# Piecewise waits for the down products, and the first x1 attention tile among the last of them

## The chip, the cores and the metric

One core of a Trainium2 chip runs one program. The metric is the device time of one execution in microseconds (us), as the median of several. A profiled execution gives the trace: start and duration of each engine's instructions, the waits and the transfers. TensorE has two clock levels, 1.2 and 2.4 GHz; the profile shows the granted clock as a share of the higher one.

## The reference, cut to what matters

Two layers on x of 32 sequences of 32 tokens, 512 wide: cross attention, attention, feed-forward, each on a layernorm and added to x. Layer 0 has a triangular solve in its attention and a gated feed-forward with weights rounded to fp8; layer 1 has ordinary attention with a position bias and a feed-forward of one product with sign weights.

```python
x = x + _L0_xattn_ref(_layernorm(x), ctx_512, ...)      # stage x0
x = x + _L0_attn_ref(_layernorm(x), ...)                # stage a0
# stage f0, weights through float8_e4m3, inner width 1536:
#   gate = silu((n @ gate_w) * gate_scale); up = (n @ up_w) * up_scale
#   x = x + ((gate * up) @ down_w) * down_scale
x = x + _L0_ffn_ref(_layernorm(x), ...)
x = x + _L1_xattn_ref(_layernorm(x), ctx_512, ...)      # stage x1, 16 heads of 32, causal
x = x + _L1_attn_ref(_layernorm(x), ...)                # stage a1
x = x + _L1_ffn_ref(_layernorm(x), ...)                 # stage f1
```

## The kernel before, in words

The 1024 tokens are eight tiles of 128 rows (four sequences each), and x stays on the chip in `xres`. Six stages x0, a0, f0, x1, a1, f1 each go over the eight tiles; tile t of stage s has the number g = 8 s + t, so f0 is 16 to 23 and x1 is 24 to 31. Every engine has its own list of instructions, written out by hand, and waits on semaphores. Products run at full precision by halves: an operand is split into a rounded part (`hi`, ScalarE) and the rest (`lo`, VectorE), and `mm3` adds hi hi, hi lo and lo hi.

The attention stages run in slots: `slot(g)` on each engine does the attention of tile g, the output projection of tile g-1, the projections of tile g+1 and the layernorm of later tiles. TensorE's order in a slot is `score(g)` (128 products of 32x32, line 1226), q of g+1, the transpose of tile g-1's output, k and v of g+1, a layernorm transpose, `attend(g)` (128 small products), output projection of g-1. VectorE's is the normalisation of tile g-1's output (line 881), softmax shift (768 to 771), layernorm statistics, transpose of the probabilities (911), splits and sums, then weight splits by `prepare`, the transposes of q and k of g+1 (803, 819), the split of tile g+2's input (755), and the residual of g-1 (862). `score(g+1)` waits for those transposes (`qk_ready`), `attend(g)` for the transposed probabilities (`p_ready`).

f0 runs in four chunks of two tiles. For each of twelve pieces m of the inner width `gate_up` makes 16 products, ScalarE takes the Silu, VectorE multiplies (`fused`), and the result is split into `fuse` (hi on ScalarE, line 657; lo on VectorE, line 1051, `fuse_ready`). After the twelve pieces come two layernorm transposes for the next chunk (line 1126) and then the 24 down products of each tile (line 1459). A single wait stands ahead of them:

```python
if i == 0:
    pe.wait_ge(fuse_ready, MT * (c + 1))
```

VectorE scales each tile's result and adds it to x (1069, 1070). In chunk 0 the last feed-forward weights are still being converted, a quarter per piece (line 699).

Weights come through two staging buffers `raw` and stay in 14 slots of memory. `load_unit(j)` on SyncE's queue loads unit j once unit j-2 has been split (`w_ready`). `prepare` splits a unit (ScalarE line 487, VectorE line 726; `sign` by lines 732 and 733), at the places of `PREPARE_AT`: x1kv at the end of f0, x1o in slot 23 (which has no attention), a1q to a1o in slots 24 to 27, sign in 28. The mean of the sign weights (`ALPHA_AT`) takes four large products after slot 29.

Of the kernel before, what the change touches and what calls it, by code (L numbers as in the profile page):

```python
# [45 lines left out]
def shape_constants():  # L46
# [24 lines left out]
         ("x1q", SPLIT, (8, 9)), ("x1kv", SPLIT, (10,)), ("x1o", SPLIT, (11, 12)),  # L71
         ("a1q", SPLIT, (0, 1)), ("a1k", SPLIT, (2, 3)), ("a1v", SPLIT, (4, 5)), ("a1o", SPLIT, (6, 7)),
# [5 lines left out]
SIGN_AT, ALPHA_AT = 28, 29  # L78
PREPARE_AT = {1: ["a0q"], 2: ["a0k"], 3: ["a0v"], 4: ["a0o"],
              ("f0", 1): ["x1q"], ("f0", 3): ["x1kv"], 23: ["x1o"],  # L80
              24: ["a1q"], 25: ["a1k"], 26: ["a1v"], 27: ["a1o"], SIGN_AT: ["sign"]}
# [46 lines left out]
def build(nc, x, ctxT, consts, w, vec, out):  # L128

    with ExitStack() as es:  # L130
# [18 lines left out]
        neg_half = sb("neg_half", [P, 1])  # L149
        scale_bc = sb("scale_bc", [P, H])  # L150
# [98 lines left out]
        RUN1, RUN2 = range(-3, 2 * TILES + 1), range(3 * TILES - 1, LAST_SLOT + 1)  # L249
# [71 lines left out]
        def slots_free(eng, name):  # L321
# [8 lines left out]
            elif name == "up2":  # L330
                eng.wait_ge(score_mm, 2 * TILES)
            elif name in ("x1kv", "x1o"):
                eng.wait_ge(down_mm, TILES)
            elif stage == "a1" or name == "sign":
                eng.wait_ge(gu_mm, MT * TILES // CHUNK)
                eng.wait_ge(down_mm, TILES)
# [122 lines left out]
        def _(act):  # L459
# [139 lines left out]
            def slot(g):  # L599
                if g != SIGN_AT:  # L600
                    for name in PREPARE_AT.get(g, ()):
                        prepare(name)
                if is_attn(g):
                    exponentials(g)
                split_o(g - 1)
# [33 lines left out]
            for c in range(TILES // CHUNK):  # L639
                for m in range(MT + 1):  # L640
                    n = c * MT + m
                    if m == 3:
                        for g in f0_normalised(c):
                            normalise(g)
                    if m < MT:
# [20 lines left out]
                for name in PREPARE_AT.get(("f0", c), ()):  # L666
                    prepare(name)
            for g in RUN2:
# [4 lines left out]
        def _(dve):  # L673
# [189 lines left out]

            def take_a(g):
# [104 lines left out]
            def slot(g):  # L969
# [22 lines left out]
                for name in PREPARE_AT.get(g, ()):  # L992
                    prepare(name)
# [11 lines left out]
                if g != 2 * TILES:  # L1005
                    residual(g - 1)

# [24 lines left out]
            for c in range(TILES // CHUNK):  # L1032
                for m in range(MT + 1):
                    n = c * MT + m
                    if m == 2:
                        if c == 0:
                            residual(2 * TILES - 1)
                        for g in f0_normalised(c):
                            ln_stats(g)
                    if m < MT:  # L1040
# [25 lines left out]
                for i in range(CHUNK):  # L1066
                    g = 2 * TILES + CHUNK * c + i
                    dve.wait_ge(down_mm, CHUNK * c + i + 1)
                    step(nc.vector.tensor_tensor(k_sb[:], ps[:, B_S + i, :], scale_bc[:], ALU.mult))
                    nc.vector.tensor_tensor(xres[:, g % TILES, :], xres[:, g % TILES, :], k_sb[:],  # L1070
                                            ALU.add).then_inc(x_new, 1)
                    dve.wait_ge(x_new, g + 1)
                for name in PREPARE_AT.get(("f0", c), ()):
                    prepare(name)
            dve.wait_ge(a1_vec_loaded, 48)
# [8 lines left out]
        def _(pe):  # L1084
# [147 lines left out]
            def score(g):  # L1232
# [3 lines left out]
                if a == 2 * TILES:  # L1236
                    pe.wait_ge(x_new, 3 * TILES)
# [138 lines left out]
            def slot(g):  # L1376
                if is_attn(g):
# [10 lines left out]
                if is_attn(g) and not attends_late(g):  # L1388
# [41 lines left out]

            ln_transpose(0)
# [10 lines left out]
            for c in range(TILES // CHUNK):  # L1442
# [4 lines left out]
                for i in range(CHUNK):  # L1447
                    n = CHUNK * c + i
                    if c == 0:
                        pe.wait_ge(u_done, 2 * TILES)  # L1450
                    else:
                        pe.wait_ge(x_new, 2 * TILES + n - 1)
                    if i == 0:
                        pe.wait_ge(fuse_ready, MT * (c + 1))
                    for m in range(MT):
                        unit = UNIT["down" + str(m // 4)]
                        pe.wait_ge(w_ready, unit + 1)
                        for j in range(2):
                            last = nc.tensor.matmul(ps[:, B_S + i, :], fuse[:, j, m, P * i:P * (i + 1)],  # L1459
                                                    weight(UNITS[unit][2][0], m % 4), start=(m == 0 and j == 0),  # L1460
# [64 lines left out]
```

## Time and profile before

| what | us |
|---|---|
| median of three runs (lowest, highest) | 772.94 (770.21, 775.3) |
| the profiled execution, its own time | 774.88 |
| span of the profiled execution, first to last instruction | 773.0 |
| TensorE products busy in the span | 706.8 |
| VectorE, ScalarE, GpSimd busy | 552.0, 279.3, 102.9 |
| mean granted TensorE clock | 0.971 |

Busy times of the engines overlap. TensorE's products are pipelined, so the duration of one is longer than the pitch from one to the next. "<-issue" behind an idle time means that the engine waited for nothing that the profile shows.

### The profile page before, as it was taken

Reading aid. Unit: us, or ns where it says so; the run is one execution under the profiler, and the core shown is the slowest. Engines: PE = TensorE matmul, PEld = TensorE weight load, DVE = VectorE, ACT = ScalarE, POOL = GpSimd, SP = SyncE. Lnnn points to the kernel's source line nnn. Section 1 sums busy time; section 2 is a strip of 40 time slices with the busy share of each in tenths; the row PEclk is TensorE's granted clock in tenths of the full one; section 3 lists DMA queues with packets and bytes.
Section 4 is the critical chain, followed back from the end, with each engine's and each line's share of the span. In section 5 each row is a group of like instructions: output and inputs, shape, how many; then the busy total and the mean of one; then the engine's idle time right before and its main releaser. Section 6 shows DMA issues by size and latency. Waiting matters only on the chain.

```text
span 773.0 us, 33975 instructions
## 1 busy us (share of the span) xinstructions
PE 706.8 (91%) x15594; PEld 587.1 (76%) x15594; DVE 552.0 (71%) x1039; ACT 279.3 (36%) x502; POOL 102.9 (13%) x191
## 2 busy tenths in 40 slices
PE   7899988989999999878979999987999999999965
PEld 6787867767777777767969898966887888877854
DVE  5898746877888787775855453546997777877763
ACT  4542242434534524442844241523432211122121
POOL 3210121121021010100001010111010101211121
PEclk9999999999999999989999999997999999999988
DMA  8333000010101010101120030022310000000001
GB/s 295 106 117 116 3 6 3 7 58 5 58 4 59 3 59 4 59 3 58 56 83 1 1 123 1 1 81 92 101 29 3 3 4 3 3 17 16 15 16 55
DMA packets 16654, 33.32 MB, mean 43 GB/s; under 512 B 2048, under 2 KB 2176, under 8 KB 16512
## 3 DMA queue, kind: packets, MB, share of 16 engines
q1 hardware_dynamic: 15856, 29.95, 11.6%
q8 instruction: 123, 2.02, 1.1%
q0 software_dynamic: 512, 1.05, 0.7%
q14 instruction: 19, 0.16, 0.1%
q10 hardware_dynamic: 144, 0.15, 0.1%
HBM read 29.05 MB, written 2.10 MB: 40 GB/s over the span
## 4 chain that ended last, share of the span: by engine, by line
PE 74%; DVE 11%; issue 9%; ACT 2%; POOL 1%; DMA 1%; SPq 0%; DVEq 0%; ACTq 0%; POOLq 0%
PE ps L1226 15%; PE ps L1092 12%; PE ps L1096 11%; PE ps L1425 11%; PE ps L1094 10%; PE ps L1459 6%; PE ps L1126 3%; PE ps L1247 2%; PE ps L1216 2%; PE ps L1288 1%; DVE stats L749 1%; DMA xres<-x 1%; DVE row_max L770 1%; DVE sc L768 1%; PE ps L1257 1%
## 5 line engine op out<-in xcount | busy, mean ns | idle before, releaser
L1092 PE MATMUL ps<-wt,a_hi 128*128 128x512 f32 x252 | 107.2, 425 | 0.3 <-issue 0.2
L1096 PE MATMUL ps<-wt,a_lo 128*128 128x512 f32 x252 | 102.4, 406 | 0.1
L1094 PE MATMUL ps<-wt,a_hi 128*128 128x512 f32 x252 | 101.7, 403 | 0.3 <-issue 0.3
L1226 PEld LDWEIGHTS ps<-solve 32*32 32x32 f32 x5120 | 72.1, 108 | 30.5 <-issue 21.5
L1226 PE MATMUL ps<-solve 32*32 32x64 f32 (+1 forms) x5120 | 79.5, 215 | 16.1 <-issue 6.0
L434 POOL TENSOR_SCALAR norm<-mean_var 128x1 f32<-128x1 f32 x48 | 13.8, 288 | 582.3 <-DVE mean_var L750 581.7
L1425 PE MATMUL ps<-a_hi,wt 128*128 128x256 f32 x320 | 77.0, 284 | 1.8 <-issue 1.8
L1425 PE MATMUL ps<-a_lo,wt 128*128 128x256 f32 x320 | 76.7, 281 | 0.0
L523 ACT ACTIVATE ex<-sc 128x512 f32<-128x512 f32 x32 | 20.2, 632 | 149.7 <-DVE sc L771 149.7
L1425 PEld LDWEIGHTS ps<-a_hi,wt 128*128 128x128 f32 x320 | 61.3, 192 | 2.1 <-issue 1.9
L503 ACT ACTIVATE xn<-xres,norm 128x512 f32<-128x512 f32 x48 | 39.0, 814 | 61.7 <-POOL norm L440 61.7
L1425 PEld LDWEIGHTS ps<-a_lo,wt 128*128 128x128 f32 x320 | 60.9, 190 | 0.2
L1092 PE MATMUL ps<-wt,o_hi 128*128 128x512 f32 x128 | 56.4, 441 | 2.6 <-issue 2.5
L1092 PEld LDWEIGHTS ps<-wt,a_hi 128*128 128x128 f32 x252 | 48.9, 194 | 12.7 <-issue 2.0
L1096 PEld LDWEIGHTS ps<-wt,a_lo 128*128 128x128 f32 x252 | 48.6, 193 | 11.9 <-issue 0.5
L1094 PEld LDWEIGHTS ps<-wt,a_hi 128*128 128x128 f32 x252 | 49.0, 195 | 9.5
L1096 PE MATMUL ps<-wt,o_lo 128*128 128x512 f32 x128 | 53.3, 416 | 0.0
L1459 PE MATMUL ps<-wt 128*128 128x512 f32 x192 | 46.2, 401 | 7.7 <-issue 7.7
L1094 PE MATMUL ps<-wt,o_hi 128*128 128x512 f32 x128 | 52.2, 408 | 0.0
L510 ACT ACTIVATE a_hi<-ps 128x512 fp32r<-128x512 f32 x48 | 28.0, 590 | 66.2 <-PE ps L1126 66.2
L1459 PEld LDWEIGHTS ps<-wt 128*128 128x128 f32 x192 | 37.0, 194 | 16.2 <-issue 8.5
L1045 DVE SCALAR_TENSOR_TENSOR sc<-ps,gu_scale,ex 128x256 f32<-128x256 f32 x48 | 23.2, 484 | 33.5 <-ACT ex L649 32.7
(132 smaller groups left out, 1440.2 us busy)
## 6 DMA issues: line engine op xcount, KB each, us to landing
raw<-gate_w SPq DMA_DIRECT2D x3, 1024.0 KB, 5.3
raw<-up_w SPq DMA_DIRECT2D x3, 1024.0 KB, 5.3
raw<-down_w SPq DMA_DIRECT2D x3, 1024.0 KB, 5.4
raw<-a_wqkv SPq DMA_DIRECT2D x3, 1024.0 KB, 5.2
raw<-x_wo SPq DMA_DIRECT2D x2, 1024.0 KB, 6.7
raw<-a_wo SPq DMA_DIRECT2D x2, 1024.0 KB, 5.5
out<-xres SPq DMA_DIRECT2D x8, 256.0 KB, 2.0
xres<-x SPq DMA_DIRECT2D x1, 1280.0 KB, 11.3
```

Source lines behind the costliest of these rows:

```text
L503: nc.scalar.activation(xn[:, i % 2, :], xres[:, g % TILES, :], ACT.Identity, scale=norm[:, i % 2, 1:2], bias=norm[:, i % 2, 2:3]).then_inc ...
L510: nc.scalar.activation(a_hi[:, i % 2, :, :], ps[:, ln_bank(g), :].rearrange("p (k t) -> p k t", k=KT), ACT.Copy).then_inc(a_hi_ready, 1)
L523: nc.scalar.activation(ex[:, 0, :], sc[:, 0, :], ACT.Exp).then_inc(exp_done, 1)
L1045: nc.vector.scalar_tensor_tensor(out=sc[:, m % 2, 0:CHUNK * P], in0=ps[:, GU_BANKS[n % 4], CHUNK * P:2 * CHUNK * P], scalar=gu_scale[:, 1, ...
L1092: nc.tensor.matmul(dst, hi(k), w_hi_of(k), start=(k == 0), stop=False)
L1094: nc.tensor.matmul(dst, hi(k), w_lo_of(k), start=False, stop=False)
L1096: last = nc.tensor.matmul(dst, lo(k), w_hi_of(k), start=False, stop=(k == nk - 1))
L1126: last = nc.tensor.transpose(ps[:, ln_bank(g), P * k:P * (k + 1)], xn[:, i % 2, P * k:P * (k + 1)], ident)
L1216: last = nc.tensor.matmul(ps[:, sign_bank(g), :], part[:, i % 2, k, :], weight(UNITS[UNIT["sign"]][2][0], k), start=(k == 0 and j == 0), s ...
L1226: last = nc.tensor.matmul(dst(h, rows), lhs(h, rows), rhs(h, rows), start=True, stop=True)
L1425: last = nc.tensor.matmul(ps[:, bank, CHUNK * P * half:CHUNK * P * (half + 1)], slot_mem(UNITS[unit][2][0])[:, col0:col0 + P], part[:, :, ...
L1459: last = nc.tensor.matmul(ps[:, B_S + i, :], fuse[:, j, m, P * i:P * (i + 1)], weight(UNITS[unit][2][0], m % 4), start=(m == 0 and j == 0) ...
```

## The change

- f0: `down(c, i, ms)` makes the down products of some pieces of a tile and waits for each piece by itself. In chunk 0, pieces 0 to 7 of both tiles come first, then pieces 8 to 11 of both.
- The second tile of the last chunk (tile 23) has its products cut: q, k and v of tile 24, four pieces, `score(24)`, eight pieces, `attend(24)`. Slot 23 is gone, and slot 24 has neither score nor attend of its own. VectorE's residuals of tiles 22 and 23 move accordingly (`f0_residual`).
- x1kv is split inside the last chunk, into the memory of gate0, and x1o in slot 24. a1q to a1o and sign are split one slot later; on VectorE these splits move from ahead of the q and k transposes to the end of the slot. a1q gets other memory.
- ScalarE computes one Exp of a constant at the end of f0, ahead of the first softmax.

```diff
-         ("x1q", SPLIT, (8, 9)), ("x1kv", SPLIT, (10,)), ("x1o", SPLIT, (11, 12)),
-         ("a1q", SPLIT, (0, 1)), ("a1k", SPLIT, (2, 3)), ("a1v", SPLIT, (4, 5)), ("a1o", SPLIT, (6, 7)),
+         ("x1q", SPLIT, (8, 9)), ("x1kv", SPLIT, (0,)), ("x1o", SPLIT, (11, 12)),
+         ("a1q", SPLIT, (1, 10)), ("a1k", SPLIT, (2, 3)), ("a1v", SPLIT, (4, 5)), ("a1o", SPLIT, (6, 7)),
          ("sign", SIGN, (13,))]
...
-SIGN_AT, ALPHA_AT = 28, 29
+SIGN_AT, ALPHA_AT = 29, 30
 PREPARE_AT = {1: ["a0q"], 2: ["a0k"], 3: ["a0v"], 4: ["a0o"],
-              ("f0", 1): ["x1q"], ("f0", 3): ["x1kv"], 23: ["x1o"],
-              24: ["a1q"], 25: ["a1k"], 26: ["a1v"], 27: ["a1o"], SIGN_AT: ["sign"]}
+              ("f0", 1): ["x1q"], 24: ["x1o"],
+              25: ["a1q"], 26: ["a1k"], 27: ["a1v"], 28: ["a1o"], SIGN_AT: ["sign"]}
+KV_IN_F0 = 5
...
-        RUN1, RUN2 = range(-3, 2 * TILES + 1), range(3 * TILES - 1, LAST_SLOT + 1)
+        RUN1, RUN2 = range(-3, 2 * TILES + 1), range(3 * TILES, LAST_SLOT + 1)
+        LAST_CHUNK = TILES // CHUNK - 1
...
-            elif name in ("x1kv", "x1o"):
+            elif name == "x1kv":
+                eng.wait_ge(gu_mm, MT * (TILES // CHUNK - 1) + KT)
+            elif name == "x1o":
                 eng.wait_ge(down_mm, TILES)
             elif stage == "a1" or name == "sign":
                 eng.wait_ge(gu_mm, MT * TILES // CHUNK)
...
             def slot(g):
-                if g != SIGN_AT:
+                if g not in (3 * TILES, SIGN_AT):
                     for name in PREPARE_AT.get(g, ()):
                         prepare(name)
                 if is_attn(g):
                     exponentials(g)
+                if g == 3 * TILES:
+                    prepare("x1o")
                 split_o(g - 1)
...
+                    if (c, m) == (LAST_CHUNK, KV_IN_F0):
+                        prepare("x1kv")
...
+            nc.scalar.activation(exp_table[:], neg_half[:], ACT.Exp)
+            normalise(3 * TILES + CHUNK)
+            take_v(3 * TILES)
             for g in RUN2:
                 slot(g)
...
+            def f0_residual(g):
+
+                dve.wait_ge(down_mm, g - 2 * TILES + 1)
+                step(nc.vector.tensor_tensor(k_sb[:], ps[:, B_S + g % CHUNK, :], scale_bc[:], ALU.mult))
+                nc.vector.tensor_tensor(xres[:, g % TILES, :], xres[:, g % TILES, :], k_sb[:],
+                                        ALU.add).then_inc(x_new, 1)
+                dve.wait_ge(x_new, g + 1)
...
                 if is_attn(g):
                     sum_p()
-                for name in PREPARE_AT.get(g, ()):
-                    prepare(name)
+                if g == 3 * TILES:
+                    f0_residual(g - 1)
                 rotate_q(g + 1)
                 take_q(g + 1)
...
                 if g != 2 * TILES:
                     residual(g - 1)
+                for name in PREPARE_AT.get(g, ()):
+                    prepare(name)
...
+                    if (c, m) == (LAST_CHUNK, KV_IN_F0):
+                        prepare("x1kv")
...
+                if c < LAST_CHUNK:
+                    for i in range(CHUNK):
+                        f0_residual(2 * TILES + CHUNK * c + i)
                 for name in PREPARE_AT.get(("f0", c), ()):
                     prepare(name)
+            ln_stats(3 * TILES + CHUNK)
+            f0_residual(3 * TILES - 2)
+            take_q(3 * TILES)
+            take_k(3 * TILES)
             dve.wait_ge(a1_vec_loaded, 48)
             for g in RUN2:
                 slot(g)
...
-                    pe.wait_ge(x_new, 3 * TILES)
+                    pe.wait_ge(x_new, 3 * TILES - 1)
...
             def slot(g):
-                if is_attn(g):
+                if is_attn(g) and g != 3 * TILES:
                     score(g)
                 issue(q_project(g + 1))
...
-                if is_attn(g) and not attends_late(g):
+                if is_attn(g) and not attends_late(g) and g != 3 * TILES:
                     attend(g)
...
+            def down(c, i, ms):
+
+                for m in ms:
+                    unit = UNIT["down" + str(m // KT)]
+                    pe.wait_ge(w_ready, unit + 1)
+                    if i == 0:
+                        pe.wait_ge(fuse_ready, MT * c + m + 1)
+                    for j in range(2):
+                        last = nc.tensor.matmul(ps[:, B_S + i, :], fuse[:, j, m, P * i:P * (i + 1)],
+                                                weight(UNITS[unit][2][0], m % KT), start=(m == 0 and j == 0),
+                                                stop=(m == MT - 1 and j == 1))
+                if ms[-1] == MT - 1:
+                    last.then_inc(down_mm, 1)
...
-                for i in range(CHUNK):
-                    n = CHUNK * c + i
-                    if c == 0:
-                        pe.wait_ge(u_done, 2 * TILES)
-                    else:
-                        pe.wait_ge(x_new, 2 * TILES + n - 1)
-                    if i == 0:
-                        pe.wait_ge(fuse_ready, MT * (c + 1))
-                    for m in range(MT):
-                        unit = UNIT["down" + str(m // 4)]
-                        pe.wait_ge(w_ready, unit + 1)
-                        for j in range(2):
-                            last = nc.tensor.matmul(ps[:, B_S + i, :], fuse[:, j, m, P * i:P * (i + 1)],
-                                                    weight(UNITS[unit][2][0], m % 4), start=(m == 0 and j == 0),
-                                                    stop=(m == MT - 1 and j == 1))
-                    last.then_inc(down_mm, 1)
+                if c == 0:
+                    pe.wait_ge(u_done, 2 * TILES)
+                    for ms in (range(2 * KT), range(2 * KT, MT)):
+                        for i in range(CHUNK):
+                            down(c, i, ms)
+                else:
+                    for i in range(CHUNK):
+                        pe.wait_ge(x_new, 2 * TILES + CHUNK * c + i - 1)
+                        if c < LAST_CHUNK or i == 0:
+                            down(c, i, range(MT))
+            first = 3 * TILES
+            issue(q_project(first))
+            issue(k_project(first))
+            issue(v_project(first))
+            down(LAST_CHUNK, 1, range(KT))
+            score(first)
+            down(LAST_CHUNK, 1, range(KT, MT))
+            attend(first)
             for g in RUN2:
                 slot(g)
```

## Rows read from the trace of the kernel before

**Rows 1.** The page's head.

```profile
span 773.0 us, 33975 instructions
```

**Rows 2.** Chain that ended last, f0: start us, us, engine, tile and line.

```profile
389.13 4.19 issue
393.32 12.72 PE ps L1459 x48
...
466.07 11.16 PE ps L1459 x48
...
500.52 1.16 issue
```

**Rows 3.** Timeline of VectorE at the end of the first and last chunk: start, duration.

```profile
389.55 0.41 DVE L1051 TENSOR_TENSOR wt<-sc,wt 128x256 fp32r<-128x256 f32 x1
...
394.31 0.69 DVE L699 SCALAR_TENSOR_TENSOR wt<-raw,fp 128x512 fp32r<-128x512 f32 x1 [0.49 <-ACT raw L473]
...
500.59 0.99 DVE L1051 TENSOR_TENSOR wt<-sc,wt 128x256 fp32r<-128x256 f32 x2
```

**Rows 4.** Stretches: busy of PE, PEld, DVE, ACT, POOL; PEclk, DMA.

```profile
520.00:526.00 6.00, 5.93 (x138) 5.00 (x139) 3.84 (x8) 4.41 (x4) 1.30 (x3) 0.50 0.57 201
...
535.00:540.00 5.00, 5.00 (x81) 4.07 (x70) 3.47 (x6) 0.63 (x1) 0.80 (x2) 0.50 0.01 3
```

**Rows 5.** Timeline of the head of x1, all engines.

```profile
516.38 2.26 DVE L726 TENSOR_TENSOR wt<-raw,wt 128x2048 fp32r<-128x2048 f32 x1
...
520.07 1.93 PE L1226 MATMUL ps<-kT,qT 32*32 32x32 f32 x128 [2.66 <-DVE kT L819]
...
528.79 1.29 PE L1226 MATMUL ps<-v_sb,pT 32*32 32x32 f32 x128
...
528.85 0.37 SPq L371 DMA_DIRECT2D raw<-a_wqkv  x1
...
530.25 0.59 PE L1226 MATMUL ps<-kT,qT 32*32 32x32 f32 x45 [0.17 <-DVE kT L819]
...
534.59 1.38 PE L1226 MATMUL ps<-kT,qT 32*32 32x32 f32 x83 [3.75 <-issue]
```

**Rows 6.** DMA queues (packets, MB, share), and DMA issues (KB, us to landing).

```profile
q8 instruction: 123, 2.02, 1.1%
...
raw<-a_wqkv SPq DMA_DIRECT2D x3, 1024.0 KB, 5.2
```

**Rows 7.** Timeline, the x1 slots 26 to 29, TensorE and VectorE.

```profile
547.28 1.29 PE L1226 MATMUL ps<-kT,qT 32*32 32x32 f32 x128
...
558.25 1.29 PE L1226 MATMUL ps<-kT,qT 32*32 32x32 f32 x128
...
564.73 1.29 PE L1226 MATMUL ps<-v_sb,pT 32*32 32x32 f32 x128
...
565.24 2.29 DVE L726 TENSOR_TENSOR wt<-raw,wt 128x2048 fp32r<-128x2048 f32 x1
...
567.45 0.71 DVE L803 STREAM_TRANSPOSE qT<-ps 128x512 f32<-128x512 f32 x1
...
568.62 0.40 PE L1096 MATMUL ps<-wt,o_lo 128*128 128x512 f32 x1
568.97 1.29 PE L1226 MATMUL ps<-kT,qT 32*32 32x32 f32 x128
...
579.88 1.29 PE L1226 MATMUL ps<-kT,qT 32*32 32x32 f32 x128
```

**Rows 8.** Timeline of slot 30, which has no weight split.

```profile
595.13 1.29 PE L1226 MATMUL ps<-kT,qT 32*32 32x32 f32 x128
...
596.46 0.69 DVE L768 SCALAR_TENSOR_TENSOR sc<-ps,cst 128x512 f32<-128x512 f32 x1
...
599.34 0.69 DVE L911 STREAM_TRANSPOSE pT<-ex 128x512 f32<-128x512 f32 x1
...
601.61 1.29 PE L1226 MATMUL ps<-v_sb,pT 32*32 32x32 f32 x128
```

More of the change, by code:

```diff
@@ L149, in build @@
         neg_half = sb("neg_half", [P, 1])
+        exp_table = sb("exp_table", [P, 1])
         scale_bc = sb("scale_bc", [P, H])
@@ L1065, in _ @@
                     split_a(g)
-                for i in range(CHUNK):
[L1067 to L1072, printed above, removed]
+                if c < LAST_CHUNK:
+                    for i in range(CHUNK):
+                        f0_residual(2 * TILES + CHUNK * c + i)
                 for name in PREPARE_AT.get(("f0", c), ()):
                     prepare(name)
+            ln_stats(3 * TILES + CHUNK)
+            f0_residual(3 * TILES - 2)
+            take_q(3 * TILES)
+            take_k(3 * TILES)
             dve.wait_ge(a1_vec_loaded, 48)
@@ L1446, in _ @@
                     ln_transpose(2 * TILES + CHUNK * (c + 1) + i)
-                for i in range(CHUNK):
-                    n = CHUNK * c + i
-                    if c == 0:
-                        pe.wait_ge(u_done, 2 * TILES)
-                    else:
-                        pe.wait_ge(x_new, 2 * TILES + n - 1)
-                    if i == 0:
-                        pe.wait_ge(fuse_ready, MT * (c + 1))
-                    for m in range(MT):
-                        unit = UNIT["down" + str(m // 4)]
-                        pe.wait_ge(w_ready, unit + 1)
-                        for j in range(2):
-                            last = nc.tensor.matmul(ps[:, B_S + i, :], fuse[:, j, m, P * i:P * (i + 1)],
-                                                    weight(UNITS[unit][2][0], m % 4), start=(m == 0 and j == 0),
-                                                    stop=(m == MT - 1 and j == 1))
-                    last.then_inc(down_mm, 1)
+                if c == 0:
[16 more added lines that the diff above has]
+            attend(first)
             for g in RUN2:
```

## The prediction, made before the result was known

> **What bounds the kernel now.** I read the page first: TensorE is busy for most of a span of 773.0 us [rows 1], so time comes off where TensorE stands still or runs slowly. Which places those are is read from the chain that ended last, from the feed-forward stage f0 on [rows 2]. There the chain is TensorE throughout, with one hole per chunk of two tiles, always in front of the 48 down products: 4.19 us in the first chunk and 1.16 us in each of the other three. After the long hole the same 48 products take 12.72 us, against 11.16 us in a later chunk.
>
> Next is the timeline at those holes [rows 3]. Before its first down product TensorE waits for all twelve pieces of `fuse`. In the first chunk the tenth piece is begun at 389.55, when TensorE has been free since 389.13: nine pieces lie ready and unused. In the last chunk only two pieces (500.59 to 501.58) are missing when TensorE comes free at 500.52.
>
> Third is the head of x1, by the granted clock of its stretches [rows 4] and in order of time [rows 5]. TensorE begins `score(24)` at 520.07 after 2.66 us of idling: VectorE has a weight split of 2.26 us (`x1o`) ahead of the transposes that score needs. From 520 to 526 the granted clock is 0.50, the 1.2 GHz level. Then `attend(24)` at 528.79 and `score(25)` at 530.25 stand back to back. The score stops after 45 of its 128 products and goes on at 534.59, 3.75 us later, and from 535 to 540 the clock is 0.50 again. Beside the stop lies a weight load issued at 528.85, and such a load lands in 5.2 us [rows 6], at about 534.1.
>
> Last are the following x1 slots [rows 7], begun by a score at 547.28, 558.25, 568.97 and 579.88: 10.97, 10.72 and 10.91 us. 10.72 is my full-rate slot.
>
> **The change, part by part.**
>
> *Down products of chunk 0.* They start as soon as the transposes end (389.13), pieces 0 to 7 of both tiles first: 32 products at 11.16/48 = 0.2325 us are 7.44 us. Pieces 8 to 11 start at 396.6. Their last weight quarter is written from 394.31 to 395.00 [rows 3], 1.6 us earlier, so nothing waits. The hole goes, 4.19 us, and with it the slow products, 12.72 - 11.16 = 1.56. Sum 5.75 us. If the 1.6 us of cover were gone, the rest of the hole would reappear at piece 8.
>
> *Down products of chunks 1 to 3.* Piece 10 is reached after 20 products, 4.65 us, while the last piece is 1.1 us late. Three holes of 1.16 go. The extra waits (one per piece) are on TensorE alone and already satisfied when reached, apart from those few. The third of these holes is counted in the head below; here stand 2 x 1.16 = 2.32 us.
>
> *x1kv splits in chunk 3.* It moves from behind the down products into step 5 of the chunk, on ScalarE and VectorE. Its half-size split is about half of 2.26 us [rows 5], 1.1 us, on each. What is queued behind it is the Silu and the multiplication of that step, which free a bank for TensorE. The chain of that stage is TensorE's alone [rows 2], so both engines have time over, and TensorE has four banks to work ahead in: I price it at 0. With no cover it would be 2.2 us. It also frees the staging buffer early, so the `a1q` load goes out inside f0 and no longer in the head.
>
> *The head of x1,* counted from the end of the last chunk's transposes (500.52 before) to the start of `score(26)` (547.28): 46.76 us before. After it I lay the work end to end. 24 down products, 5.58. 18 products for q, k, v of tile 24, 4.19 (9.77). Eight down products, 1.86 (11.63), which is longer than the two VectorE transposes. `score(24)`, 1.25 (12.88; 1.29 busy, overlapping its neighbours a little). 16 down products, 3.72 (16.60). In the meantime VectorE's chain from score to the transposed probabilities is 1.35 for the score, 2.88 from the shift's start to the transpose's (596.46 to 599.34, [rows 8]) and 0.7 for that transpose: ready at 16.6 to 16.8, so `attend(24)` waits 0.2 at most, ends at 18.05. The load of the Exp table moves to an idle ScalarE; it was beside VectorE's shift before and cost nothing (0). 18 products for tile 25 and a transpose, 4.72 (22.77). `score(25)` to 24.0. Its follower needs tile 26's split, which takes three operations of ScalarE and VectorE behind that transpose, each about as long as a VectorE pass of 0.69 [rows 8], 1.9 us in all: 0.7 of waiting (24.7). Here the `x1o` split stands on VectorE, 2.2 us, and behind it in the queue the normalisation of tile 24 and the shift of tile 25: probabilities ready at about 31.1. TensorE reaches `attend(25)` at 29.9 (score to attend is 6.48 in the slot of [rows 8]; less the score's 1.25, 5.2). It waits 1.25. With attend and the output projection, 4.24 (564.73 to 568.97, [rows 7]), `score(26)` starts at 35.4. Gain 46.76 - 35.4 = 11.35 us. The stop of 3.75 us is gone in this count, since attend and score no longer adjoin and no load is in flight at either; so are the two slow stretches.
>
> *One rule against the weave.* The products of `down` and of `score` differ in tile shape (128x128 and 32x32), and a score starts 0.35 us behind the last full product (568.62 to 568.97, [rows 7]), against a pitch of 0.23. The Trainium skill, page TensorEngine Tiling, section Key Properties, says that a change of tiling mode drains the engine. The weave adds two such changes; by that rule the head would be some 0.2 us longer (an estimate from that 0.1). The trace bears the rule out in kind.
>
> *Splits at the slots' ends.* `a1q`, `a1k`, `a1v`, `a1o` and `sign` move a slot later on both engines, and on VectorE from ahead of the q and k transposes to behind the residual. What is queued behind them now is the next slot's normalisation and softmax shift, for which TensorE waits at `attend`. The undisturbed slot shows the room [rows 8]: score at 595.13, probabilities transposed from 599.34 to 600.03 (4.9 after the score), attend at 601.61 (6.48). Room 1.57 us. A split takes 2.21 (565.24 to 567.45, [rows 7]), so attend comes 0.65 late in slots 26 to 29. In slot 30 the sign's two operations, 2.4 us, give 0.85. Together 3.45 us. Where they stand now they cost the excess over 10.72: 0.25 + 0 + 0.19 = 0.44. Net loss 3.0 us. The ends: 0 if the room is wider than I read it, 4 x 2.21 + 2.41 = 11.25 if there is none. I take 3.45, since it is read from a slot that differs in nothing else. ScalarE's halves and the five output-side waits stay covered by a whole slot. The loads of these units go out about 3.2 us into a slot, with no score right behind them.
>
> **Sum.** 5.75 + 2.32 + 11.35 - 3.0 = 16.4 us. The profiled execution took 774.88 us, 1.9 above the median of 772.94: that gives 758.5 on its own base and 756.5 on the median's. I state 757.5.
>
> **Rivals.**
>
> *The splits cost nothing at the slots' ends.* For it: in an undisturbed slot VectorE has to wait for the output projection before it can do the residual. Against it: that waiting lies ahead of the residual, the split behind it. 757.5 - 3.45 = 754.0.
>
> *The splits are fully exposed.* For it: VectorE's list of a slot plus a split is about as long as TensorE's, so lateness may not drain. Against it: 1.57 us of room. 757.5 + 11.25 - 3.45 = 765.3.
>
> *The stop comes back once.* 3.75 us and the slow stretch behind it (5 us at half clock lose at most 2.5; I take 2.0) are 5.75: 763.3. For it: loads still go out in four or five slots. Against it: loads also go out in the next slots, whose scores are unbroken [rows 7]; only where 256 small products stood in a row did one stop. I read it as TensorE's instructions arriving late behind the load; the page has an instruction queue of 123 packets, 2.02 MB [rows 6]. The Trainium skill, page Runtime: NRT & Kernel Launch, section Instruction fetch mechanics, says the stream comes in blocks of 256 instructions and that crossing a block is mostly hidden. By that rule the stop has another cause and may stay wherever score(25) goes, which is this rival's time. The row speaks against it: the stop ends as the load lands.
>
> *Not what it says.* A piece's wait could bind after all, at the `down2` weights (1.6 us of margin) or at the probabilities of tile 24, and the clock falls again: chunk 0's 5.75 would be lost, 763.2.
>
> *Slower.* Every load now leaves 3.2 us into a slot and is in flight to 8.4, across `attend` at 7.1, 256 instructions. If each of the four loads of slots 25 to 28 stopped attend as score(25) was stopped, with the slow stretch after it, 4 x 5.75 = 23 us would be added: 780.5. It decides from the third stop on (3 x 5.75 = 17.3 against 16.4). Against it: a refill has about 2 us before each load.
>
> **How the numbers follow.** Chances: forecast 0.52 (753 to 761 by itself, the runs' scatter of 2.5 us and the head's small waits), splits free 0.14, stop back 0.15, splits exposed 0.08, not what it says 0.07, slower 0.04. The range takes in the free splits less the scatter, 752, and the returned stop and the exposed splits, 765.5. A measurement of this kernel tells about 1%, 7.7 us, from no change: faster than 765.2 holds the forecast, the free splits, the stop, most of the failed weave and a part of the exposed splits, 0.88. Within 1% 0.08, slower 0.04.
>
> **What would show it.** Right: no TensorE idling above 0.3 us before a down product, all 192 of them at one pitch; `score(24)` between down products at full clock; no idling of over 2 us and no 0.50 stretch in the head; score to score about 11.4 us in slots 26 to 29, with attend waiting 0.6 to 0.9 for the transposed probabilities. Wrong: a stop inside a run of small products beside a weight load, a 0.50 stretch after one, slots of 10.7 (splits free) or 13 (exposed), or a hole at piece 8 of chunk 0.

## The result, and the profile after

| | median of its runs, us | profiled execution, us | its span, us |
|---|---|---|---|
| before | 771.79 (767.35 to 779.42, 20 runs) | 774.88 | 773.0 |
| after | 767.63 (760.28 to 773.97, 20 runs) | 765.39 | 763.2 |

The ratio is 0.9953, 95% interval 0.9932 to 0.9974: 4.2 us off instead of the forecast 16.4, and 2.1 us beyond the upper end of the range, 765.5. The two profiled executions differ by 9.5 us, since before's stands 3.1 us above its median and after's 2.2 us below. So the traces are compared stage by stage first, and the medians carry the verdict.

**Stage f0.** One row answers [rows 2], the group of down products on the page of the profile after: its last column is the idle time ahead of the group.

```profile
L1463 PE MATMUL ps<-wt 128*128 128x512 f32 x192 | 45.2, 393 | 0.0
```

No down product waits, and the 48 of chunk 0 follow each other in 11.18 us.

```profile
389.72 11.18 PE L1463 MATMUL ps<-wt 128*128 128x512 f32 x48
```

From the first gate and up product to the end of the last chunk's transposes, f0 took 141.81 us before (358.71 to 500.52) and 132.65 after (360.35 to 493.00): 9.2 us off, where 5.75 + 2.32 = 8.1 were forecast. Of these, 1.05 us fall ahead of the first down product (30.42 before, 29.37 after); from there on 8.1 came off.

**The head of x1.** TensorE in order of time, for [rows 5]: start, duration, and in brackets the idling ahead with what ended it.

```profile
493.00 5.74 PE L1463 MATMUL ps<-wt 128*128 128x512 f32 x24
...
504.71 1.29 PE L1250 MATMUL ps<-kT,qT 32*32 32x32 f32 x128
...
509.78 1.29 PE L1250 MATMUL ps<-v_sb,pT 32*32 32x32 f32 x128
...
523.83 1.24 PE L1250 MATMUL ps<-v_sb,pT 32*32 32x32 f32 x123 [0.91 <-DVE pT L931]
526.47 0.25 PE L1250 MATMUL ps<-v_sb,pT 32*32 32x32 f32 x5 [1.41 <-issue]
...
531.23 1.29 PE L1250 MATMUL ps<-kT,qT 32*32 32x32 f32 x128
```

`score(24)` runs between the down products in 1.29 us (1.93 before), `attend(24)` and `attend(25)` stand as forecast, the latter with its wait for the probabilities (0.91 against 1.25). Then comes what the forecast did not have: after 123 of 128 products of `attend(25)` TensorE stands still for 1.41 us with nothing to wait for. Behind it the granted clock is 0.50 (the value ahead of the last two), the 1.2 GHz level, as in [rows 4]:

```profile
528.00:530.00 2.00, 2.00 (x6) 1.61 (x5) 0.00 (x0) 0.34 (x1) 0.00 (x0) 0.50 0.00 0
```

The head takes 531.23 - 493.00 = 38.2 us: 46.76 before, 35.4 forecast.

**Slots 26 to 31.** The scores of slots 26 to 31 start at 531.23, 542.55, 553.88, 568.95, 580.27 and 596.33 [rows 7]. Undisturbed slots are 11.32 us, with `attend` waiting 0.57 for the probabilities. Slot 28 is 15.07, and its `attend` shows why, a second stop, after 126 products, with half clock behind it:

```profile
538.36 1.29 PE L1250 MATMUL ps<-v_sb,pT 32*32 32x32 f32 x128 [0.57 <-DVE pT L931]
...
561.01 1.27 PE L1250 MATMUL ps<-v_sb,pT 32*32 32x32 f32 x126 [0.58 <-DVE pT L931]
564.27 0.21 PE L1250 MATMUL ps<-v_sb,pT 32*32 32x32 f32 x2 [1.99 <-issue]
```
```profile
565.00:567.00 2.00, 2.00 (x6) 1.60 (x5) 0.00 (x0) 0.00 (x0) 0.00 (x0) 0.50 0.03 8
```

From `score(26)` to `score(31)` 58.61 us became 65.10: 6.5 lost, 3.0 forecast.

**Stage x0.** The prediction has no term for it, but `attend` of tiles 2 to 5, behind the splits of slots 1 to 4, shows the same wait, and in one of them lies a stop. Three rows of after, and the last one's counterpart in before:

```profile
46.47 1.29 PE L1250 MATMUL ps<-v_sb,pT 32*32 32x32 f32 x128 [0.57 <-DVE pT L931]
...
71.84 0.33 PE L1250 MATMUL ps<-v_sb,pT 32*32 32x32 f32 x16 [1.54 <-issue]
...
118.78 1.08 PE L1271 MATMUL ps<-kT_bd,kT 128*32 128x128 f32 x32 [3.00 <-ACT kT_bd L572]
```
```profile
114.58 1.08 PE L1247 MATMUL ps<-kT_bd,kT 128*32 128x128 f32 x32 [3.00 <-ACT kT_bd L567]
```

The last row of each is the first product of a0's scores: 4.2 us lost in x0. Four waits of 0.57 are 2.3 of it, and 1.1 more went in the slot with the stop of 1.54 (in that slot before had two, 1.39 and 0.45). The other 0.7 were lost before `score(2)` (38.61 before, 39.34 after), ahead of these waits.

**The account of the two traces:** f0 9.2, head 8.5 (46.76 - 38.2), slots -6.5, x0 -4.2, and 2.6 in a0 from its first slot's scores to its eighth's, where both kernels have the same program (215.87 against 213.30 us). Of these 2.6, 2.4 are stops of TensorE like the ones above, which differ from execution to execution: 8.7 us there before, 6.3 after. Together 9.6 of the 9.8 us between the spans.

### The profile page after: what moved, and what is told of

Read it like the earlier page. It is cut to its first block, busy times and chain, and to the rows that moved or that the text cites. A ratio compares the mean times of both kernels' runs of the same rounds, so it can differ in the third digit from the quotient of the medians.

```text
span 763.2 us, 34009 instructions
## 1 busy us (share of the span) xinstructions
PE 704.4 (92%) x15594; PEld 586.0 (77%) x15594; DVE 551.5 (72%) x1039; ACT 278.0 (36%) x503; POOL 101.7 (13%) x191
## 3 DMA queue, kind: packets, MB, share of 16 engines
q8 instruction: 123, 2.02, 1.1%
q0 software_dynamic: 512, 1.05, 0.7%
## 4 chain that ended last, share of the span: by engine, by line
PE 71%; DVE 16%; issue 8%; ACT 2%; POOL 1%; DMA 1%; SPq 0%; ACTq 0%; DVEq 0%; POOLq 0%
PE ps L1250 14%; PE ps L1116 11%; PE ps L1449 11%; PE ps L1120 10%; PE ps L1118 10%; PE ps L1463 6%; DVE wt L738 3%; PE ps L1150 2%; PE ps L1271 2%; DVE stats L761 2%; PE ps L1240 2%; DVE row_max L782 2%; DVE sc L780 2%; DMA xres<-x 1%; DVE pT L931 1%
## 5 line engine op out<-in xcount | busy, mean ns | idle before, releaser
L1116 PE MATMUL ps<-wt,a_hi 128*128 128x512 f32 x252 | 105.2, 417 | 0.8 <-issue 0.7
L1120 PE MATMUL ps<-wt,a_lo 128*128 128x512 f32 x252 | 100.8, 400 | 0.0
L1118 PE MATMUL ps<-wt,a_hi 128*128 128x512 f32 x252 | 100.2, 398 | 0.0
L439 POOL TENSOR_SCALAR norm<-mean_var 128x1 f32<-128x1 f32 x48 | 11.9, 248 | 575.9 <-DVE mean_var L762 575.3
L1116 PE MATMUL ps<-wt,o_hi 128*128 128x512 f32 x128 | 58.6, 458 | 1.8 <-issue 1.7
L1116 PEld LDWEIGHTS ps<-wt,a_hi 128*128 128x128 f32 x252 | 47.7, 189 | 12.8 <-issue 2.3
L1118 PEld LDWEIGHTS ps<-wt,a_hi 128*128 128x128 f32 x252 | 47.8, 190 | 9.2
L1118 PE MATMUL ps<-wt,o_hi 128*128 128x512 f32 x128 | 54.2, 423 | 0.0
L1250 PE MATMUL ps<-v_sb,pT 32*32 32x32 f32 x3072 | 32.0, 194 | 14.8 <-DVE pT L931 9.3
```

What stands on the lines that cost most here:

```text
L1116: nc.tensor.matmul(dst, hi(k), w_hi_of(k), start=(k == 0), stop=False)
L1118: nc.tensor.matmul(dst, hi(k), w_lo_of(k), start=False, stop=False)
L1120: last = nc.tensor.matmul(dst, lo(k), w_hi_of(k), start=False, stop=(k == nk - 1))
L1250: last = nc.tensor.matmul(dst(h, rows), lhs(h, rows), rhs(h, rows), start=True, stop=True)
```

## The experiments

Runs 1 to 4, 5 to 8, 9 to 12, and 13 and 14 each shared a chip and its own runs of before, and every ratio is to those. After's own ratio is from the runs above. Stops are named by the product in which they fall.

### 1 and 2. Where do the splits cost?

**mid_all** is after with all VectorE splits but `x1o` back ahead of the q and k transposes; **x0_mid** moves only x0's back (its condition is `g < 2 * TILES`).

```
+                if g != 3 * TILES:
+                    for name in PREPARE_AT.get(g, ()):
+                        prepare(name)
                 if g == 3 * TILES:
                     f0_residual(g - 1)
...
-                for name in PREPARE_AT.get(g, ()):
-                    prepare(name)
+                if not (g != 3 * TILES):
+                    for name in PREPARE_AT.get(g, ()):
+                        prepare(name)
```

> The changed kernel, with every VectorE weight split back ahead of the q and k transposes, in x0 and in x1 (x1o of slot 24 alone stays at the slot's end). Theory 1 (the pieces and the weave give what was forecast, 16 to 19 us, and the splits' new place takes most of it back: about 4 us in the x0 slots, which the prediction forgot, 3 us in the x1 slots, and stops of TensorE at attend beside the weight loads): 0.978 of the kernel before, 12 to 14 us better than the changed kernel. x0 slots of 10.7 us, x1 slots 26 to 29 of 10.7 to 11.0, no attend waiting 0.57 us for the transposed probabilities. Theory 2 (the gain of pieces and weave is itself small in most executions, because the kernel before seldom has its stop in the head): 0.988 to 0.991, only the 4 to 7 us of the waits at attend come back.

> The changed kernel, with the splits of the x0 slots alone (a0q, a0k, a0v, a0o) back ahead of the q and k transposes; those of x1 stay at the slots' ends. Theory 1 (the x0 splits cost about 4 us at the slots' ends): 0.990 of the kernel before, 4 us better than the changed kernel; the first a0 slot begins at about 114.6 us as in the kernel before and not at 118.8. Theory 2 (the later begin of a0 is scatter between executions, or a0 makes it up): 0.995, as the changed kernel.

mid_all: 758.37 us, 0.9846 (0.9815 to 0.9877), between what the two theories said. x0_mid: 762.28, 0.9897 (0.9864 to 0.9929). From after's 0.9953, x0's four splits account for 0.0056, some 4.3 us, as the traces had it, and x1's for 0.0051, 3.9 us. A difference of two such ratios is good to some 0.004, 3 us: mid_all itself gave 0.9846 here and 0.9887 in run 14. The first a0 product is back at 114.04 and 114.68, undisturbed x1 slots of mid_all at 10.7 us. But the stops stay in both, at the same two products:

```profile
521.63 1.24 PE L1254 MATMUL ps<-v_sb,pT 32*32 32x32 f32 x123 [0.91 <-DVE pT L931]
524.44 0.32 PE L1254 MATMUL ps<-v_sb,pT 32*32 32x32 f32 x5 [1.58 <-issue]
...
558.28 1.27 PE L1254 MATMUL ps<-v_sb,pT 32*32 32x32 f32 x126
561.73 0.26 PE L1254 MATMUL ps<-v_sb,pT 32*32 32x32 f32 x2 [2.18 <-issue]
```

That is mid_all. The slot's end does not make them.

### 3. Do the weight loads make the stops?

**tiny_loads** is after with four loads cut to 16 of their 128 rows; the rest of these weights is left out.

```
+                src = w[name]
+                if name in ("a1k", "a1v", "a1o", "sign"):
+                    dst, src = dst[0:16], src[0:16]
-                sp.dma_start(dst, w[name]).then_inc(raw_loaded[j % 2], 16)
+                sp.dma_start(dst, src).then_inc(raw_loaded[j % 2], 16)
```

> The changed kernel, with the loads of a1k, a1v, a1o and sign cut to 16 of their 128 rows (the rest of these weights is left out, so stages a1 and f1 compute with other numbers); every split, wait and product stays. Theory 1 (the stops of 1.4 and 2.0 us inside attend(25) and attend(28), with the slow stretch after each, come from the weight loads on their way at that moment): no stop in the attends of slots 24 to 29, x1 slots of 11.3 us throughout, 5 to 7 us better than the changed kernel in an execution that had both stops, about 0.989 of the kernel before. Theory 2 (the stops have another cause, for instance the small context loads of GpSimd's queue or the products themselves): stops and slow stretches stay, 0.995.

761.39 us, 0.9867 (0.9825 to 0.9908). Both stops are gone with an unchanged program on TensorE; `attend(28)` runs through:

```profile
561.99 1.29 PE L1253 MATMUL ps<-v_sb,pT 32*32 32x32 f32 x128 [0.57 <-DVE pT L934]
```

So the loads are needed for these stops. They and what follows them cost after 0.0086, some 6.6 us (again within 0.004).

### 4, 7 and 8. The parts alone

**ends_only**: before with the splits at the slots' ends. **pieces_only**: before with the piecewise waits. **weave_mid**: mid_all without them.

```
 ends_only, VectorE's slot:
-                for name in PREPARE_AT.get(g, ()):
-                    prepare(name)
                 rotate_q(g + 1)
...
                     residual(g - 1)
+                for name in PREPARE_AT.get(g, ()):
+                    prepare(name)
 pieces_only, TensorE: down() as in the change, and
+                    for ms in (range(2 * KT), range(2 * KT, MT)):
+                        for i in range(CHUNK):
+                            down(c, i, ms)
 weave_mid, against mid_all:
-                        pe.wait_ge(fuse_ready, MT * c + m + 1)
+                        pe.wait_ge(fuse_ready, MT * (c + 1))
```

> The kernel before, with the VectorE weight splits moved from ahead of the q and k transposes to the slots' ends and nothing else (units keep their slots). Theory 1 (the place costs 0.6 us for each split, in x0 and in x1, and provokes stops at attend; in slot 23 alone it lets score(24) begin 2.2 us sooner): 1.006 to 1.012, 5 to 9 us slower. Theory 2 (the place is nearly free and the changed kernel's small gain comes from small gains of its other parts): 0.998 to 1.002.

> The kernel before, with the down products waiting piece by piece (and in chunk 0 in two passes) and nothing else. Theory 1 (the four holes of f0 and the slow products behind the first are all that bound there): 5.75 + 3 x 1.16 = 9.2 us, 0.988; no idling above 0.3 us before any of the 192 down products, stop in score(25) as before. Theory 2 (part of it is given back at the head of x1, where VectorE's weight splits set the start of score(24)): 0.992 to 0.995.

> The kernel mid_all without the piecewise waits: tile 24 among the last down products and x1kv split in f0, weight splits ahead of the q and k transposes, but twelve pieces awaited ahead of each chunk's down products. Theory 1 (the gains of pieces and weave add up, and mid_all's 0.985 is 9 us of pieces and 3 us of weave, the weave's 10 us having been reduced by the two stops at attend): 0.996 to 0.998; holes of 4.2 and three times 1.2 us in f0 as before, stops at attend(25) and attend(28) as in mid_all. Theory 2 (the pieces gain little in most executions and the weave most of it): 0.988.

ends_only: 777.69, 1.0104 (1.0074 to 1.0134), 8 us slower by itself. That is more than waits: its trace also has a stop in `attend(28)`, where the kernel before, with the same list of TensorE, has none.

```profile
558.68 0.58 PE L1226 MATMUL ps<-v_sb,pT 32*32 32x32 f32 x26 [2.16 <-issue]
```

pieces_only: 763.87, 0.9897 (0.986 to 0.9934), 7.9 us faster; 9.2 were expected, with all four holes. By these ratios one part of the change alone does better than the whole (0.9953). weave_mid: 769.92, 0.999 (0.9958 to 1.0023): the weave without the pieces gains nothing that can be measured. Its trace has both stops (1.75 and 1.19 us), while the kernel before, whose stop the weave removes, has a smaller one in run 9.

### 5, 6 and 12. Does the place in the program decide?

mid_all with the first heads of `score(24)` computed twice, which moves all later instructions of TensorE along: 4 heads are 64 instructions (**shift_quarter**), 8 are 128 (**shift_half**), 16 are 256 (**shift_full**), counting a weight load and a product for each block.

```
+                if g == 3 * TILES:
+                    blocks(col(ps[:, B_S, :]), col(qT), col(kT), slice(0, 8))
                 blocks(col(ps[:, B_S, :]), col(qT), col(kT)).then_inc(score_mm, 1)
```

> The kernel mid_all, in which score(24) makes the products of its first eight heads twice: TensorE's program is 128 instructions (64 weight loads, 64 products, 0.6 us) longer from there on. Theory 1 (the stops inside attend(25) and attend(28) lie at borders of TensorE's instruction blocks of 256: 123 and 126 products into a run, so that a block of small products alone is used up in 1.3 us after a load has delayed the fetch): with the borders half a block away both stops are gone or fall where products of 0.23 us lie beside them; 0.974 to 0.978, 5 to 8 us better than mid_all. Theory 2 (the stops belong to what runs at that time, not to the place in the program): stops after about the same time and at the same attends, 0.985 to 0.987.

> The control for shift_half: the kernel mid_all, in which score(24) makes all sixteen heads twice, 256 more instructions, one whole block, 1.25 us. Theory 1: borders fall on the same products as in mid_all, so the stops are at product 123 of attend(25) and 126 of attend(28) again; 0.986, 1 to 2 us worse than mid_all and 8 to 10 us worse than shift_half. Theory 2 (any lengthening of the head moves the loads against the products, and that is what counts): the same time as shift_half but for 0.6 us.

> The kernel mid_all, in which score(24) makes the products of its first four heads twice: 64 more instructions, 0.3 us, so that the block borders lie 32 products earlier and no run of small products is as long as in shift_half (whose doubled score had a stop of 1.7 us behind it). Theory 1 (place in the program): stops at product 123 of attend(25) and 126 of attend(28) gone; 0.978 to 0.982, better than mid_all. Theory 2: stops stay, 0.985.

762.28 (0.9893, 0.9849 to 0.9938), 764.01 (0.9925, 0.9889 to 0.9961) and 761.42 (0.9857, 0.981 to 0.9904). With 128 instructions both stops leave `attend(25)` and `attend(28)`. With 64 the first falls after 91 products of `attend(25)`, 32 earlier, and a stop of 0.72 stands in `score(28)`. With 256 both are back at the very same products, 123 and 126:

```profile
531.23 0.25 PE L1254 MATMUL ps<-v_sb,pT 32*32 32x32 f32 x5 [2.02 <-issue]
...
567.01 0.22 PE L1254 MATMUL ps<-v_sb,pT 32*32 32x32 f32 x2 [1.88 <-issue]
```

So a stop falls on a border that comes every 256 instructions. The traces bear it out for every stop: when TensorE's weight loads, products and semaphore waits are counted from the first one, each of the 22 stops in the x1 head and slots of 13 runs stands 192 or 193 instructions behind a multiple of 256. pieces_only has 43 more waits ahead of `score(25)`, and its stop there comes after 23 products and not after 45. None of the three is shown to be faster than mid_all, and shift_half misses the 0.974 to 0.978 expected, as the doubled score brings its own stop (1.72 and 2.42 us in the larger two). These two came with no load on its way: from 500 to 508.5 us only instruction packets moved in either. A long run of small products is enough.

### 9, 10 and 11. What was the old stop worth?

**before_b** is before once more; **before_tiny** is before, and **mid_tiny** mid_all, with the four loads cut as in run 3 (the rest of these weights is left out).

> The kernel before once more, unchanged, for a second trace of it. Theory 1 (the stop of 3.75 us in score(25) and the slow stretch after it, 5.75 us that the prediction took off in full, are not in every execution: pieces_only, with the same program in x1, shows none above 0.6 us): from score(24) to score(26) less than the 27.2 us of the first trace, 22 to 25. Theory 2 (the stop is there in most executions): 27 us again.

> The kernel before, with the loads of a1k, a1v, a1o and sign cut to 16 of 128 rows (the rest of these weights is left out, so a1 and f1 compute with other numbers). Theory 1 (the stop in the head of the kernel before is seldom): 0.996 to 1.000 of the kernel before. Theory 2 (it is in most executions and costs 5.75 us): 0.992 to 0.993.

> The kernel mid_all with the same four loads cut (the rest of these weights left out). Theory 1 (pieces and weave save what the prediction laid end to end without the stop of the kernel before, 19.4 - 5.75 = 13.7 us, and the two new stops at attend with their slow stretches, 3.8 us each, took some of it back): no stop in x1, against before_tiny 13 to 15 us, 0.977 to 0.980 of the kernel before. Theory 2 (the weave saves little even without stops): 0.985, as mid_all.

before_b, one execution of 771.6 us, has the stop of `score(25)` at the same product, but of half the size [rows 5]; from `score(24)` to `score(26)` it takes 24.4 us, where the first trace takes 27.2:

```profile
532.49 1.17 PE L1226 MATMUL ps<-kT,qT 32*32 32x32 f32 x83 [1.85 <-issue]
```

In ends_only and pieces_only, whose `attend(24)` and `score(25)` adjoin in the same way, it is 0.94 and 0.53. before_tiny takes 771.78 us, 1.0004 (0.9974 to 1.0034): there the stop is 0.57, but the score now waits 1.90 for its transposes, and nothing is gained. mid_tiny takes 754.39, 0.9767 (0.9729 to 0.9806): against before_tiny, pieces and weave without stops in x1 are worth 17.4 us. 13 to 15 were expected: the forecast's 19.4 for these parts contains 5.75 for the old stop, and before_tiny has only 0.57 of it. In mid_tiny's trace the head takes 36.0 us (493.74 to 529.73), where 35.4 were forecast.

### 13 and 14. A load that has landed, and stops later

The stop of `attend(28)` in mid_all begins 3.9 us after the load beside it has landed (issued at 550.39, 5.3 to landing; 126 products end at 559.55). The packets of the instruction queue show why. Run 14 (**mid_all_b**) is mid_all again; run 13 (**mid_late**) holds two of its loads back.

```
+                if name == "a1k":
+                    sp.wait_ge(k_mm, attn_index(3 * TILES + 2) + 1)
+                if name == "sign":
+                    sp.wait_ge(q_mm, attn_index(3 * TILES + 5) + 1)
                 dst = raw[:, j % 2, :]
```

> The same loads in the same size as in the version with all VectorE splits back ahead of the transposes, two of them held back: a1k until the k products of tile 26 are done, sign until the q products of tile 29. Theory (an instruction packet of 16 KB moves once per 256 instructions of TensorE, its block can be used 2.3 to 3.0 us later, the next packet comes no sooner than 3.5 us behind it, and a packet due while a 1 MB load moves is held until the load has moved): with the sign load held, the two packets at 1.1 and 4.8 us behind the start of score(28), where the cut loads had them, move before the load, and not at 3.4 and 7.0 as with the load sent early; a1k's likewise. The stops of 1.58 us in attend(25) and 2.18 us in attend(28) and the half-rate stretches behind them go; a stop of up to 0.5 us may show in score(29), whose packet falls at the end of the held load. Gain over the version with early loads 3.8 us of stops and 1 to 2.5 of slow products, so 753 to 755.5 us, about what the cut loads gave (754.4). Rival (any 1 MB load beside a slot costs its stop, wherever it stands): the stops move to other runs of small products, and the time stays within 1.5 us of the version with early loads, about 759. Second rival: the held loads come late for their splits, and a split waits for its load; slower than 759.

> The version with all VectorE splits back ahead of the transposes again, on the same chip as the one with two loads held, so that the two can be set against each other: 758 to 760 us (758.4 when it was first timed), both stops there, in attend(25) behind 123 products and in attend(28) behind 126.

mid_late: 757.79 us, 0.9834 (0.9792 to 0.9876); mid_all_b, on the same chip: 761.45, 0.9887 (0.9844 to 0.9929). Below is what the DMA engines moved from 0.6 to 0.7 us ahead of `score(28)` on, in 40 slices of 0.25 us, with the queue of instructions; a slice of 66 with nothing beside it is one packet of 16 KB. First mid_all_b, from 550.00 (`score(28)` at 550.74), then mid_late, from 549.00 (549.57):

```profile
GB/s 0 90 172 49 106 197 123 344 418 401 393 418 418 410 320 213 115 74 0 0 0 0 0 0 0 0 0 0 0 0 0 66 0 115 147 0 0 0 0 0
...
q8 instruction: 2, 0.03, 1.2%
```
```profile
GB/s 0 0 0 0 0 0 0 66 0 0 0 0 0 0 0 0 0 0 0 0 0 0 66 8 90 74 8 25 229 393 401 434 401 410 418 393 393 451 328 66
...
q8 instruction: 3, 0.05, 2.2%
```

In mid_late the packets move at 550.75 and 554.50, 1.2 and 4.9 us behind the score, and the load follows; a third packet comes at its end, at 558.50. In mid_all_b the load comes first, to 554.5: one packet moves only at its end, at 554.25, the next at 557.75, 3.5 and 7.0 behind the score. `attend(28)` shows what that costs, mid_all_b first:

```profile
557.24 1.27 PE L1254 MATMUL ps<-v_sb,pT 32*32 32x32 f32 x126
560.18 0.22 PE L1254 MATMUL ps<-v_sb,pT 32*32 32x32 f32 x2 [1.67 <-issue]
```
```profile
556.06 1.29 PE L1258 MATMUL ps<-v_sb,pT 32*32 32x32 f32 x128
```

Both stops are gone in mid_late (`attend(25)` had 1.47 in mid_all_b), and the load that was held crosses an unbroken slot. The gain is 3.7 us where 5 to 6 were expected (the two intervals overlap, but five of the six executions of mid_late were shorter than every one of mid_all_b): the two stops were 3.1 us here, and behind them the clock had stayed at 1.00 in mid_all_b, so no slow products were to be had back. mid_late is faster than before, and by the ratios faster than after.

## Why the prediction was wrong, by its own steps

The forecast gain was 16.4 us. In the traces, 9.5 came.

- **Down products, chunks 0 to 2** (5.75 + 2.32): right. From the first down product on f0 gave 8.1, and pieces_only, with the fourth hole, 7.9 where 9.2 were expected.
- **The head** (11.35): **the mis-sized term.** It gave 8.5. The order of the work and its waits came as laid out; the sentence that failed is "The stop of 3.75 us is gone in this count". That stop went, and another came, in `attend(25)`: 1.41 us, and with some 8 products at 0.43 instead of 0.23 us behind it 3.0 in all, the 2.8 that are missing. The reason given, "no load is in flight at either", holds for the two places that it names, `attend(24)` and `score(25)`. The next load went out at 519.73, landed at 524.80 and lay across the start of `attend(25)` (523.83); the packet that the stop waited for moved at 523.94. What counts is whether a load holds up an instruction packet in the microseconds before. Without the loads the rest of the term was nearly right: mid_tiny's head took 36.0 us.
- **The value of the old stop** (5.75 within the head) rested on one execution. With the same order of work the stop there is 0.53 to 1.85 us in three others (before_b, ends_only, pieces_only), and the kernel without these loads is no faster. The profiled execution stood 3.1 us above the median of 20 runs, which the text put at 1.9 of three.
- **Splits at the slots' ends** (-3.0): right per slot (0.57 and 0.77 of waiting, against 0.65 and 0.85). The slots lost 6.5 and not 3.0 because of the stop in `attend(28)`: 2.0, and about 1.5 of slow products.
- **A step that is not in the prediction at all:** `slot()` serves x0 too, and `PREPARE_AT` puts `a0q` to `a0o` in its slots 1 to 4. Those splits moved as well: 4.2 us by the traces, 4.3 by x0_mid. ends_only measures the whole move at 8 us, the stop that came with it included, against the 3.0 of the sum.

In the traces these are x0 4.2, slots 3.5, head 2.8, less 1.1 more in f0 and 2.6 of chance in a0: 6.8 of the 6.9 us between 16.4 and 9.5. The other 5.3, from 9.5 to 4.2, are the two traces' distances from their medians.

The rival "the stop comes back once" (763.3 us) named the right mechanism, and a stop came back twice. The rival "slower" named the right place, `attend` with a load in flight across it: two of its four loads brought a stop, each costing 3.0 to 3.5 us and not 5.75. That instructions arrive late behind a load is borne out by runs 3 and 13, and the place where they do by run 6.

The Trainium skill, page Runtime: NRT & Kernel Launch, section Instruction fetch mechanics, says that the stream is refilled in blocks of 256 instructions and that crossing a block is mostly hidden. The runs agree on the size of the block (shift_full), and on the rest for the 192 down products, which idle for 0.0 us in all; at the border behind 126 products of 32x32 they show 1.2 to 2.2 us, and there the measurement decides.

The prediction's own argument, that "the stop ends as the load lands", put a median of 5.2 us in place of the load itself. That one landed at 535.43, 6.58 us after its issue and 0.8 behind the end of the stop, and in mid_all a stop ends 6.0 us after the landing.

"Only where 256 small products stood in a row did one stop" holds in the x1 slots [rows 7]. The trace of before has 14 stops at these borders, each over 0.3 us in one idle stretch marked "issue", and they add up to 18.05 us: 4.2 in x0, 10.1 in a0, and the 3.75 that the prediction read. One in a0 needs no load, as from 120 to 131 us nothing moves but three instruction packets:

```profile
125.81 1.57 PE L1226 MATMUL ps<-solve 32*32 32x64 f32 x100
128.90 0.39 PE L1092 MATMUL ps<-wt,o_hi 128*128 128x512 f32 x1 [1.52 <-issue]
```
```profile
GB/s 0 0 0 0 0 0 0 60 0 0 0 0 0 0 0 0 0 0 0 0 0 0 60 0 0 0 0 0 0 0 0 0 0 0 0 0 60 0 0 0
```

Two things stay open. Which of the other stops in x0 and a0 come from loads was not tried. And why some stops are followed by half clock and others, as in mid_all_b, are not, no run separates.

## What to carry to other kernels

When a placement rule is edited, list every stage whose loop reads it before costing one of them. An idle gap of "issue" inside a run of tiny products was a late instruction block in every trace here: see where the borders of 256 instructions fall in the runs of tiny products, count the waits in, and keep large loads away from the few microseconds ahead of them, by a wait on the load's queue. Do not book the whole of such a gap as a gain from a single execution, and add up such gaps over the whole program before pricing one of them.

## What the runs showed of the hardware

TensorE's instructions arrive in packets of 16 KB: 123 packets, 2.02 MB [rows 6]. The trace after has as many, for 15594 products, as many weight loads and 406 waits and drains, 123.4 times 256. In the 22 stops counted above, work went on 2.2 to 3.0 us after a packet had begun to move (526.47 after 523.94 in after, 561.73 after 558.77 in mid_all, 534.59 after 532.25 in before). In none of the 16 traces do two packets begin closer than 3.2 us. In after, mid_all and mid_all_b the packet due beside a 1 MB load came with the load's end, and the following one 3.4 us or more behind it (554.33 and 557.77 in mid_all_b). In before it moved at 532.25 in the middle of the load, whose bytes ran from 529.75 to 535, so how long a load holds a packet back differs. A block of small products alone is used up in 1.3 us, so there a late packet is seen in full.
